# The last 64 columns of two slots turned together in the rounds, with scans and narrower products in the routing

### Which function is being tuned?

```python
probs = softmax(x @ router_w)                       # 8 experts
gates, idx = top_k(probs, 2); gates = gates / sum(gates)
g = silu(einsum('bsd,edh->bseh', x, w_gate))        # D 192, hidden 192
u = einsum('bsd,edh->bseh', x, w_up)
routed = einsum('bse,bsed->bsd', dense_g, einsum('bseh,ehd->bsed', g * u, w_down))
shared = silu(x @ ws_gate) * (x @ ws_up) @ ws_down  # hidden 768
alpha = sigmoid(x @ sg_w + sg_b)
return h + alpha * shared + (1 - alpha) * routed    # x is the norm of h
```

### What was edited?

In the rounds, the last 64 columns of slots 0 and 1 lie beside each other, so that one transpose of 128 columns turns both, slot 0's into partitions 0 to 63 of the bank and slot 1's into 64 to 127; slot 2's keep a transpose of their own. For that, a row's number and gate stand ahead of its 192 columns, slot 1's rows are loaded in two parts with their last columns first, and its gated values are written in two parts. The copies and the subtractions of the last columns are each done in two parts, by half of the partitions. Ahead of the rounds, the router takes high and low weights side by side (64 columns, 3 products in place of 5) and VectorE adds the halves; the counts take float32r operands; the places are found by scans in place of repeated shifted sums; `divide` of the last group and one shared product move earlier. At the end, the routed rows are added one half at a time, at most three of them ahead of the last shared product.

```diff
+ROW_AT = (D + 2 + P // 2, 2 * (D + 2 + P // 2), 0)
+ROWS = ROW_AT[1] + 2 + P
+KEPT = (1, 2, 0)
 HTILES = SHARED // P
...
         s_sum = sem("s_sum")
         s_out = sem("s_out")
+        def tail_of(x, odd, high=True):
+            at = D1 * (odd if high else 1 - odd)
+            return x[at:at + D1, :].rearrange("p (t q) -> p t q", q=P)[:, odd::2, :]
+        def tails_in(b, odd, tiles):
+            return b[D1 * odd:D1 * odd + D1, 0:(tiles + 1 - odd) // 2 * P].rearrange("p (t q) -> p t q", q=P)
         def wait(eng, s, value):
...
                 for j in range(LANES):
-                    sp.dma_start(xs[:, odd, j, :], sorted_x[bass.ds((i * LANES + j) * P, P), :]
-                                 ).then_inc(s_xl[odd * LANES + j], 16)
+                    rows, at = sorted_x[bass.ds((i * LANES + j) * P, P), :], odd * ROWS + ROW_AT[j]
+                    if j == 1:
+                        sp.dma_start(xs[:, at - D + P:at], rows[:, 2 + P:ROW]).then_inc(s_xl[odd * LANES + j], 16)
+                        sp.dma_start(xs[:, at:at + 2 + P], rows[:, 0:2 + P]).then_inc(s_xl[odd * LANES + j], 16)
+                    else:
+                        sp.dma_start(xs[:, at:at + ROW], rows).then_inc(s_xl[odd * LANES + j], 16)
...
-                act.activation(xst[odd][0:D1, 2, :], bank[1][0:D1, 0:LANES * P], ACT.Copy).then_inc(s_xhi, 1)
+                for j in range(2):
+                    act.activation(tail_of(xst[odd][:, 2, :], j), tails_in(bank[1], j, LANES),
+                                   ACT.Copy).then_inc(s_xhi, 1)
...
-                act.activation(hsT[0:HID - P, 2, :], bank[6][0:HID - P, 0:LANES * P], ACT.Copy).then_inc(s_hTc, 1)
+                for j in range(2):
+                    act.activation(tail_of(hsT[:, 2, :], j), tails_in(bank[6], j, LANES),
+                                   ACT.Copy).then_inc(s_hTc, 1)
...
-                                bank[7][:, 0:GT * ROUTER].rearrange("p (t c) -> p t c", t=GT)[:, :, 0:EXPERTS + 1]
-                                ).then_inc(s_lgv, 1)
+                dve.tensor_reduce(lg[:, g * GT:(g + 1) * GT, :],
+                                  bank[7][:, 0:2 * GT * ROUTER].rearrange("p (t a c) -> p t c a", t=GT,
+                                                                          a=2)[:, :, 0:EXPERTS + 1, :],
+                                  AX.X, ALU.add).then_inc(s_lgv, 1)
...
+            dve.tensor_scalar(ones[:, :], below, 0.0, 1.0, ALU.mult, ALU.add).then_inc(s_ones, 1)
+            dve.tensor_scalar(behind[:, :], below, 1.0, None, ALU.subtract).then_inc(s_ones, 1)
...
+            divide(GROUPS - 1, 1)
             normed3(2)
-            divide(GROUPS - 1, 1)
             low3(1)
             low3(2)
...
+            dve.wait_ge(s_clear, 2)
+            dve.wait_ge(s_const, 5)
             dve.wait_ge(s_cnt, 1)
-            step(dve.tensor_copy(run[:, 0, EXPERTS:, :], bank[1][:, 0:P].rearrange("p (t e) -> p t e", t=TILES)))
-            for n, d in enumerate((1, 2, 4, 8)):
-                a, b = n % 2, 1 - n % 2
-                step(dve.tensor_tensor(run[:, b, EXPERTS:, :], run[:, a, EXPERTS:, :],
-                                       run[:, a, EXPERTS - d:EXPERTS - d + TILES, :], ALU.add))
-            total = run[:, 0, EXPERTS + TILES - 1, :]
...
+            step(dve.tensor_tensor(tmp[:, :, :], bank[0][:, 0:P].rearrange("p (e t) -> p t e", t=TILES),
+                                   run[:, :, :].rearrange("p e t -> p t e"), ALU.add))
...
-            for n, d in enumerate((1, 2, 4)):
...
-                step(dve.tensor_tensor(ends[:, b, 4:], ends[:, a, 4:], ends[:, a, 4 - d:4 - d + EXPERTS], ALU.add))
+            step(dve.tensor_tensor_scan(ends[:, 1, 4:], fresh[:, 0, 1:1 + EXPERTS], ends[:, 0, 4:], 0.0,
+                                        ALU.mult, ALU.add))
             step(dve.scalar_tensor_tensor(out=tmp[:, :, :],
...
+                rows = xs[:, odd * ROWS:odd * ROWS + LANES * ROW_AT[0]].rearrange("p (j c) -> p j c", j=LANES)
+                dve.tensor_copy(kept[:, odd, :, :], rows[:, :, 0:2]).then_inc(s_kept, 1)
                 dve.tensor_tensor(xst[odd][:, 1, :], bank[0][:, 0:LANES * P], xst[odd][:, 0, :].bitcast(F32),
                                   ALU.subtract).then_inc(s_xlo, 1)
-                dve.wait_ge(s_xhi, 2 * i + 2)
-                dve.tensor_tensor(xst[odd][D1:P, 2, :], bank[1][0:D1, 0:LANES * P], xst[odd][0:D1, 2, :].bitcast(F32),
-                                  ALU.subtract).then_inc(s_xlo, 1)
+                for j in range(2):
+                    dve.wait_ge(s_xhi, 3 * i + 2 + j)
+                    dve.tensor_tensor(tail_of(xst[odd][:, 2, :], j, False), tails_in(bank[1], j, LANES),
+                                      tail_of(xst[odd][:, 2, :], j).bitcast(F32), ALU.subtract).then_inc(s_xlo, 1)
...
                 dve.wait_ge(s_si, LANES * i + j + 1)
-                dve.scalar_tensor_tensor(out=hs[:, j, :], in0=bank[2 + j][:, HID:2 * HID],
-                                         scalar=kept[:, odd, j, 1:2], in1=sgs[:, j, :], op0=ALU.mult,
-                                         op1=ALU.mult).then_inc(s_hs, 1)
+                gate = kept[:, odd, KEPT[j], 1:2]
+                parts = ((2 * P, 0, P), (HID, P, HID)) if j == 1 else ((j * HID, 0, HID),)
+                for at, a, b in parts:
+                    dve.scalar_tensor_tensor(out=hs[:, at:at + b - a], in0=bank[2 + j][:, HID + a:HID + b],
+                                             scalar=gate, in1=sgs[:, j, a:b], op0=ALU.mult,
...
+                for j in range(2):
+                    dve.wait_ge(s_hTc, 3 * i + 2 + j)
+                    dve.tensor_tensor(tail_of(hsT[:, 2, :], j, False), tails_in(bank[6], j, LANES),
+                                      tail_of(hsT[:, 2, :], j).bitcast(F32), ALU.subtract).then_inc(s_hTl, 1)
...
-            def add_routed(g):
+            def add_routed(g, k):
                 tiles = slice(g * GT, (g + 1) * GT)
-                for k in range(2):
-                    dve.wait_ge(s_back[g][k], 16)
-                    if k:
-                        dve.wait_ge(s_sum, 2 * g + 1)
-                    dve.tensor_tensor(h[:, tiles, :], back[k][:, tiles, :], h[:, tiles, :], ALU.add).then_inc(s_sum, 1)
+                dve.wait_ge(s_back[g][k], 16)
+                if k:
+                    dve.wait_ge(s_sum, 2 * g + 1)
+                dve.tensor_tensor(h[:, tiles, :], back[k][:, tiles, :], h[:, tiles, :], ALU.add).then_inc(s_sum, 1)
             for m in range(HTILES):
                 shared_hidden(3, m)
                 if m == 0:
                     results(ROUNDS - 1, 0)
                 if m >= HTILES - 3:
-                    add_routed(m - HTILES + 3)
-            add_routed(GROUPS - 1)
+                    add_routed((m - HTILES + 3) // 2, (m - HTILES + 3) % 2)
...
+                    mm = pe.matmul(bank[6][0:2 * ROUTER, :], wr[:, b:b + 2, :].rearrange("p a r -> p (a r)"),
+                                   x3t[:, a, g * GN:(g + 1) * GN], start=k == 0, stop=k == 2)
                 mm.then_inc(s_lgT, 1)
...
                 pe.wait_ge(s_lgc, g + 1)
                 wait(pe, s_lgv, g)
...
                 pe.wait_ge(s_pick, k + 1)
-                for n, w in ((1, ones[:, :]), (0, below)):
-                    mm = pe.matmul(bank[n][:, 0:P], w, pick[:, k, :, :].rearrange("p t e -> p (t e)"),
+                for n, w in ((1, ones), (0, behind)):
+                    mm = pe.matmul(bank[n][:, 0:P], w[:, :], pick[:, k, :, :].rearrange("p t e -> p e t"),
                                    start=k == 0, stop=k == 1)
...
             logits(1)
+            shared_up(0, 1, (0,))
             transposes3(GROUPS - 1)
             logits(2)
-            shared_up(0, 1, (0,))
...
+                    pe.wait_ge(s_xl[odd * LANES + j], (16, 32, 16)[j] * (pair + 1))
                 if i >= 3:
                     pe.wait_ge(s_ys, LANES * (i - 2))
+                at = [odd * ROWS + a + 2 for a in ROW_AT]
                 for j in range(LANES):
-                    pe.transpose(bank[0][:, j * P:(j + 1) * P], xs[:, odd, j, 0:P], ident[:, :])
-                for j in range(LANES):
-                    mm = pe.transpose(bank[1][0:D1, j * P:(j + 1) * P], xs[:, odd, j, P:D], ident[:, :])
-                mm.then_inc(s_xT, 1)
+                    pe.transpose(bank[0][:, j * P:(j + 1) * P], xs[:, at[j]:at[j] + P], ident[:, :])
+                pe.transpose(bank[1][:, 0:P], xs[:, at[0] + P:at[0] + 2 * P], ident[:, :])
+                pe.transpose(bank[1][0:D1, P:2 * P], xs[:, at[2] + P:at[2] + D], ident[:, :]).then_inc(s_xT, 1)
...
-                    pe.wait_ge(s_xlo, 2 * i + 2)
+                    pe.wait_ge(s_xlo, 3 * i + 3)
                 for n, (x, w) in enumerate(pieces(xst[odd], wgu, bass.ds(e * CHUNK, CHUNK), slice(j * P, (j + 1) * P))):
...
-                for j in range(LANES):
-                    pe.wait_ge(s_hs, LANES * i + j + 1)
```

(104 more changed lines are left out.)

14 lines of the change are left out of this document (4 added, 10 removed).

### What did one profiled run look like?

The page is one execution under the profiler, slowest core; times in us unless marked ns, Lnnn a source line. Parts: engine busy times, 40 slices in busy tenths (PEclk is TensorE's granted clock), DMA queues, the critical chain, the costliest instruction groups (busy, mean ns, idle before and its releaser), DMA issues.

```text
span 283.4 us, 5191 instructions
## 1 busy us (share of the span) xinstructions
PE 266.9 (94%) x1622; PEld 238.7 (84%) x1622; DVE 192.5 (68%) x562; ACT 141.4 (50%) x321; POOL 120.8 (43%) x136
## 2 busy tenths in 40 slices
PE   1679999999999997999999999899999999999996
PEld 1658888998898896667998988799999999998875
DVE  1899897687467697758437322166888888886286
ACT  3519948838828834426313102135766766764210
POOL 0340664445444680100477777300555555556300
PEclk9999999999999999999999999999999999999999
DMA  4519994005006006000024222332334334212396
GB/s 135 187 24 311 257 191 131 0 10 160 1 2 167 0 2 250 1 3 0 28 82 127 73 71 86 92 87 65 95 101 122 116 100 127 71 59 69 112 348 251
DMA packets 20798, 29.16 MB, mean 103 GB/s; under 512 B 3031, under 2 KB 15402, under 8 KB 20774
## 3 DMA queue, kind: packets, MB, share of 16 engines
q1 hardware_dynamic: 17256, 21.76, 27.1%
q0 software_dynamic: 3408, 7.02, 7.2%
q10 hardware_dynamic: 110, 0.08, 0.1%
HBM read 16.38 MB, written 12.46 MB: 102 GB/s over the span
## 4 chain that ended last, share of the span: by engine, by line
PE 62%; DVE 12%; POOL 9%; issue 8%; DMA 5%; ACT 2%; POOLq 1%; SPq 0%; DVEq 0%; ACTq 0%
PE bank L1380 12%; POOL sorted_x L473 8%; PE bank L1180 7%; PE bank L1187 6%; PE bank L1155 4%; PE bank L1259 4%; PE bank L1139 4%; PE bank L1197 4%; PE bank L1401 3%; PE bank L1153 2%; PE bank L1399 2%; PE bank L1242 2%; PE bank L1371 2%; PE bank L1387 2%; PE bank L1373 2%
## 5 line engine op out<-in xcount | busy, mean ns | idle before, releaser
L1242 PE MATMUL bank<-x3t,wgu 128*128 128x512 f32 x240 | 58.8, 399 | 0.0
L482 POOL DMA_INDIRECT routed<-ys,dest x39 | 37.9, 972 | 47.1 <-DVE ys L1052 39.2
L1242 PEld LDWEIGHTS bank<-x3t,wgu 128*128 128x128 f32 x240 | 44.6, 188 | 10.3
L473 POOL DMA_INDIRECT sorted_x<-x,pos x32 | 32.6, 1017 | 29.6 <-DVE pos L965 20.2
L598 ACT ACTIVATE sg<-bank 128x512 f32<-128x512 f32 x24 | 14.3, 597 | 50.3 <-PE bank L1242 50.2
L783 DVE TENSOR_TENSOR hid<-bank,sg 128x512 f32<-128x512 f32 x24 | 16.6, 690 | 28.8 <-ACT sg L598 20.9
L1259 PE MATMUL bank<-wsdn,hid 128*128 128x192 f32 x192 | 32.4, 326 | 0.6 <-DVE hid L783 0.6
L1259 PEld LDWEIGHTS bank<-wsdn,hid 128*128 128x128 f32 x192 | 31.4, 190 | 1.3 <-issue 1.0
L409 POOL TENSOR_TENSOR rstd<-var_eps,half_neg 128x4 f32<-128x4 f32 x12 | 12.8, 1066 | 41.4 <-DVE var_eps L689 41.3
L422 POOL TENSOR_TENSOR wgu<-stage,wgu 128x768 fp32r<-128x768 f32 x12 | 22.0, 1854 | 10.0 <-DVE xt L718 9.8
L1380 PE MATMUL bank<-wgu,xst_even 128*128 x105 | 21.6, 347 | 0.0
(11 more groups left out here) (158 smaller groups left out, 551.2 us busy)
## 6 DMA issues: line engine op xcount, KB each, us to landing
stage<-w_gu_dram SPq DMA_DIRECT2D x12, 384.0 KB, 3.4
sorted_x<-zero SPq DMA_DIRECT2D x1, 3783.0 KB, 21.8
xs<-sorted_x SPq DMA_DIRECT2D x39, 97.0 KB, 1.9
wgu<-routed SPq DMA_DIRECT2D x8, 384.0 KB, 6.3
stage<-w_dn_dram SPq DMA_DIRECT2D x4, 384.0 KB, 4.7
out_dram<-h SPq DMA_DIRECT2D x3, 384.0 KB, 4.9
ids<-windows_dram SPq DMA_DIRECT2D x4, 198.0 KB
routed<-ys,dest POOLq DMA_INDIRECT x39
```

The lines of the kernel that those rows point to most:

```text
L473: pool.indirect_dma_start(out=sorted_x, out_offset=bass.IndirectOffsetOnAxis(ap=pos[:, k, t:t + 1].bitcast(U32), axis=0), in_=x3[:, t, :], ...
L482: pool.indirect_dma_start(out=routed, out_offset=bass.IndirectOffsetOnAxis(ap=dest[:, odd, j:j + 1].bitcast(U32), axis=0), in_=ys[:, odd, ...
L1242: mm = pe.matmul(bank[2 + 2 * (m % 2) + k][:, :], w, x, start=n == 0, stop=n == 4)
```

### What were the times without the change?

| | |
|---|---|
| median of 3 runs | 285.24 us (284.92 to 286.95) |
| profiled execution: its time, its span | 285.31 us, 283.4 us |
| busy: TensorE, VectorE, ScalarE, GpSimd | 94%, 68%, 50%, 43% of the span |
| chain that ended last, by engine | PE 62%, DVE 12%, POOL 9%, issue 8%, DMA 5% |
| 188 to 252 us, in the rounds: busy PE, DVE, ACT, POOL | 64.00, 53.07, 42.64, 29.17 of 64 us |
| 112 to 137 us, the routing: busy PE, DVE, ACT, POOL | 24.53, 19.37, 10.99, 1.01 of 25 us |
| product of 128x512 on VectorE (L783), mean | 690 ns |
| granted TensorE clock | 1.00, full speed, in every stretch looked at |

### Faster or slower?

The edit cost 1.1% of the run time.

The changed kernel took 288.66 us (median of 4 runs, 288.02 to 289.85), the kernel before 285.08 us beside it. The ratio is 1.0112, with a 95% interval of 1.0075 to 1.0149: slower by 3.6 us. The profiled execution took 289.25 us, with a span of 287.5 us against 283.4.

A forecast was written before the change was run, and what follows sets the result against it. It took a loop through VectorE to bind the rounds, about 5.45 us each against TensorE's 5.10. Rounds, stretch ahead and end gave 285.24 + 1.6 - 0.3 - 0.3 = 286.2 us; it predicted 286.0, range 282.8 to 287.8.

The forecast's parts named there:

- TensorE never idle in the rounds: In the rounds: 12 transposes become 10, 0.22 us less TensorE a round, 2.9 us in 13 if nothing else binds.
- VectorE's added work makes a loop that binds: In the rounds: VectorE's cycle becomes about 5.45 us, above 5.32 before and TensorE's 5.10; twelve rounds lose about 1.6 us.
- the three splits: In the rounds: two low-part subtractions and slot one's gated product each become two instructions, 0.5 us more VectorE a round.
- VectorE's wait of 0.48 us for ScalarE: In each round: waiting for ScalarE's copy of turned values, taken as VectorE's spare time; some 0.1 us is latency and stays.
- The way to a faster kernel that I named: In the rounds: splits overlap, costing VectorE under 0.2 us each round; TensorE's 5.10 us binds, 282.0 us; over 1% faster 0.14.
- The scatter starts 0.6 us earlier: Ahead of the rounds: scans, router and counts save work, much falls into waits; 0.6 us off the scatter's start.
- the 2.5 us that I had TensorE save: Ahead of the rounds: the router and the counts take about 2.5 us less of TensorE.
- 0.3 us for the fourth load: Ahead of the rounds: the fourth load takes 0.3 us back from the scatter's earlier start; 0.3 us of gain arrives.
- At the end, 0.3 us: At the end: TensorE's 0.6 us wait for the hidden product goes, but VectorE's sums leave only 0.3 us gained.

### Why was the prediction wrong?

It forecast 286.0 us, a little slower, within 282.8 to 287.8 (its terms add up to 286.2); the kernel took 288.66, against 285.08 before. The main cause of the loss is VectorE's added work in the rounds, where SyncE loads rows, TensorE turns them and the gated values, and VectorE subtracts to leave the low parts. The turn of two slots' last columns together saves TensorE 0.22 us a round and makes VectorE do two subtractions in two pieces each, 0.37 us more on a loop through both engines that had no slack: a round went from 5.32 to 5.58 us, the rounds from 72.04 to 74.31. The kernel before with the rounds' change alone took 289.37 us (ratio 1.0113), and with 0.26 us of VectorE's small instructions taken away from the changed kernel its rounds fell back to 5.31 us. The second cause is one operand of the counts, made on VectorE beside GpSimd's work: 1.90 us, and 3.45 where TensorE's clock fell behind it. With such a fall it outweighs the 2.27 us of the rounds, but the routing behind it became 1.25 us shorter.

Forecast and measured in the profiled execution, stage by stage: ahead of the scatter -0.6 and +2.20 us (+0.65 with the clock held), scatter to first turn of rows +0.3 and +0.81, the rounds +1.6 and +2.27, the end -0.3 and -0.22. The largest miss is the first.

- **TensorE never idle in the rounds, 2.9 us won if nothing else binds.** The 0.11 us per transpose was right, the condition was not met. Only one of the two transposes saved lies on the loop, by the timeline that in the turn of the gated values: with both done twice in the changed kernel, a round grew by 0.11 us, not by 0.22.
- **VectorE's added work makes a loop that binds, about 1.6 us lost.** The mechanism was right, its size was off. I sized the three splits at 0.5 us, and they took 0.50, of which 0.13 lies outside this loop. But I took VectorE's wait of 0.48 us for ScalarE as spare time, of which 0.1 stays. Most of it is the handover within the loop: 0.28 us of it remains in a round that VectorE binds. And the loop closes earlier than I said, at the bank that the last subtraction frees for slot 2's second product, not at the last gated product. With that, 5.32 + 0.38 - 0.12 = 5.58 us, and the rounds lost 2.27 us. The way to a faster kernel that I named, splits of under 0.2 us a round, did not come.
- **The scatter starts 0.6 us earlier.** This is the step that failed. I counted what the diff takes from the routing, and that was there: router to scatter became 1.25 us shorter, less than the 2.5 us that I had TensorE save, as its waits there grew from 1.82 to 3.25 us in sum. I didn't count what it adds to VectorE ahead of that, the two instructions that make the 128x128 count operands `ones` and `behind`, as they look cheap. `behind` took 1.86 us beside GpSimd's subtraction, and TensorE waited 1.9 us for VectorE's next result. The row that warned was in the trace of before: an instruction of 128x16 took 1.74 us at the same place. With both operands made later `behind` took 0.21 us, the stretch from the last attention group to the router was back from 26.33 at its 22.87 us, and the kernel took 287.60 us against 286.02 (ratio 1.0038, 0.9998 to 1.0078).
- **0.3 us for the fourth load.** The stretch from the scatter to the first turn grew by 0.81 us. With the fourth load it took 0.44 us more than the changed kernel with the rounds of before, and 0.69 more in the kernel before with the rounds' change alone; the rest has no cause shown. SyncE issues these loads 0.37 to 0.48 us apart, and TensorE's first turn waits for all of a round (start us, us, engine, line, operation):

```profile
182.81 0.33 SPq L393 DMA_DIRECT2D xs<-sorted_x  x1
183.18 0.44 SPq L390 DMA_DIRECT2D xs<-sorted_x  x1
183.66 0.43 SPq L391 DMA_DIRECT2D xs<-sorted_x  x1
```

- **At the end, 0.3 us.** The last product's wait of 0.6 us went, and the end became 0.22 us shorter. This held.

### What carries over to other kernels?

Trading an instruction of the engine that looks full for pieces on one that waits a little pays only if the wait is slack: add up one turn of the loop, handovers included, and compare it with the round. Look for the first instruction that a bank or buffer is freed for, since the loop closes there. And place even small VectorE instructions by what GpSimd does at that moment; a long one of the same kind already in the trace at that place shows the price.

### What did the runs show of the hardware?

- Cutting a VectorE subtraction of 384 columns in two costs 0.06 us when both pieces use the same partitions, and 0.18 when the second uses the other half (0.59, 0.65 and 0.77 us to the next start; no run changed the halves alone). A fulfilled wait between them changes neither.
- A 128x128 `tensor_scalar` took 0.22 us, and the next one of its size 1.86 us while GpSimd subtracted 128x768. Made later, beside a GpSimd instruction of 128x4, the same one took 0.21 us.
- Behind a wait of TensorE of 1.9 us (in the changed kernel it was busy 2.08 of the 4 us around it), the granted clock fell to 1.2 GHz for a while in four of five profiled executions (0.65 in the mean of 88 to 92 us) and held at 2.4 GHz in one; the fall cost 1.55 us (26.33 against 24.78).
- SyncE issued the loads of a round 0.37 to 0.48 us apart (182.81, 183.18, 183.66 and 184.13 us).
